# Attention loop: thin matmuls set among dense ones, a second buffer for the transposed input, and a new order of stages

### What is the reference?

```python
h = h + _L0_attn_ref(_layernorm(h, axis=-1), Wqk_w, Wqk_b, Wv_w, Wv_b, Wo_w, Wo_b)

def _L0_attn_ref(x, Wqk_w, Wqk_b, Wv_w, Wv_b, Wo_w, Wo_b):
    H, HEAD_DIM, E = 8, 128, 16
    qk = (x @ Wqk_w.T + Wqk_b).reshape(b, n, H, E, 2)
    q = jnp.transpose(qk[..., 0], (0, 2, 1, 3))
    k = jnp.transpose(qk[..., 1], (0, 2, 1, 3))
    v = jnp.transpose((x @ Wv_w.T + Wv_b).reshape(b, n, H, E), (0, 2, 1, 3))
    attn = jax.nn.softmax(jnp.einsum('bhqd,bhkd->bhqk', q, k), axis=-1) / HEAD_DIM ** 0.5
    out = jnp.einsum('bhsl,bhlv->bhsv', attn, v)
    return jnp.transpose(out, (0, 2, 1, 3)).reshape(b, n, H * E) @ Wo_w.T + Wo_b
```

### What does the change do?

The list of stages is reordered on SyncE, TensorE, ScalarE and VectorE. On TensorE the key and value projections become two stages (the key copies on ScalarE now wait for `qkr`, signalled after the key projection), the weighted values are cut into two halves, and the output projection into its bias matmuls, which now come first, and two halves. The transposed input gets two buffers, in `room`, and its transpose may run one image further ahead (the count in `qkv` starts at 2). The reload of the input for the residual is moved from offset 0 to offset -1, and the input's first load stands first in SyncE's list.

```diff
--- before.py
+++ after.py
@@ -621,7 +621,6 @@
         ones = sb("ones", [P, 1])
         xl = sb("xl", [P, D])
         xT = sb("xT", [P, KT, P])
-        pair16 = xT[:].rearrange("p a b -> p (a b)").bitcast(F16).rearrange("p (k a b) -> p k a b", k=2, a=KT)
         eo, kus, kb = sb("eo", [P, 2]), sb("kus", [P, 2]), sb("kb", [P, 2])
         bo3, ones3 = sb("bo3", [3, D], BF16), sb("ones3", [3, P], BF16)
         wpair = sb("wpair", [P, 2, 2, KT, P], F16)
@@ -654,7 +653,7 @@
             prologue = {"qc": scores[:, 0, 0:1], "kc": scores[:, 1, 0:1], "vc": scores[:, 4, :],
                         "crow": small[:, 0:2 * P + 2 * HEADS], "U": y[:, 0:KT * 2 * HEADS]}
             xh, xlow = xp[:, 0:D], xp[:, D:2 * D]
-            xTh, xTl = pair16[:, 0], pair16[:, 1]
+            xT16 = [w["room"][:, k, :].bitcast(F16).rearrange("p (k a b) -> p k a b", k=2, a=KT) for k in range(2)]
             free = w["wqkv"][:].rearrange("p j t k -> p (j t k)")
             PK = HEADS * KEYS
             p = [free[:, i * PK:(i + 1) * PK].rearrange("p (h k) -> p h k", h=HEADS) for i in range(2)]
@@ -736,12 +735,12 @@
                         sp.wait_ge(s["ones16"], 1)
                         sp.wait_ge(s["xh"], b + 1)
                         sp.wait_ge(s["qkv"], b + 1)
-                        sp.dma_start_transpose(xTh, xh).then_inc(s["xTh"], 16)
+                        sp.dma_start_transpose(xT16[k][:, 0], xh).then_inc(s["xTh"], 16)
 
                     def turn_l(b, turn, k):
                         sp.wait_ge(s["ones16"], 1)
                         sp.wait_ge(s["xlow"], b + 1)
-                        sp.dma_start_transpose(xTl, xlow).then_inc(s["xTl"], 16)
+                        sp.dma_start_transpose(xT16[k][:, 1], xlow).then_inc(s["xTl"], 16)
 
                     def store(b, turn, k):
                         sp.wait_ge(s["x1"], b + 1)
@@ -751,7 +750,7 @@
                         sp.wait_ge(s["xl1l"], b + 1)
                         sp.dma_start(dram["xp"][b], room[:, 8 + k % 2, :].bitcast(F16)).then_inc(s[f"paired{k % 2}"], 16)
                     sp.dma_start(bo8, dram["bo"].rearrange("(t k) -> t k", k=P)).then_inc(s["bo8"], 16)
-                    pipeline(sp, [(store_pair, -5), (load, 3), (turn_h, 1), (turn_l, 1), (store, -3), (reload, 0),
+                    pipeline(sp, [(load, 3), (store_pair, -5), (turn_h, 1), (turn_l, 1), (store, -3), (reload, -1),
                                   (ffn_in, 0), (bias_rows, 0), (quant_out, -1), (quant_in, 1)], 8, 28)
                     sp.dma_start(bo[:], dram["bo"].partition_broadcast(P)).then_inc(s["bo"], 16)
                     sp.wait_ge(s["bo"], 16)
@@ -764,7 +763,8 @@
 
                 @block.tensor
                 def _(pe):
-                    def column(b, j):
+                    def column(b, j, k):
+                        xTh, xTl = xT16[k][:, 0], xT16[k][:, 1]
                         out = qkv[:, j, :] if j < 2 else vnew
                         for kt in range(KT):
                             for part in range(2):
@@ -784,15 +784,17 @@
                             pe.wait_ge(s["wlow"], 1)
                         after(pe, s["qk"], b)
                         after(pe, s["mean"], b - 4)
-                        column(b, 0)
-
-                    def project_kv(b, turn, k):
-                        column(b, 1)
+                        column(b, 0, k)
+
+                    def project_k(b, turn, k):
+                        column(b, 1, k).then_inc(s["qkr"], 1)
+
+                    def project_v(b, turn, k):
                         after(pe, s["kv"], b)
                         after(pe, s["o2"], b - 1)
                         if isinstance(b, int) and b == 0:
                             pe.wait_ge(s["wlow"], 2)
-                        column(b, 2).then_inc(s["qkv"], 1)
+                        column(b, 2, k).then_inc(s["qkv"], 1)
 
                     def turn_p(b, turn, k):
                         pe.wait_ge(s["p"], b + 1)
@@ -819,14 +821,20 @@
                         pe.wait_ge(s["s0"], b + 1)
                         pairs(b, 1)
 
-                    def values(b, turn, k):
-                        pe.wait_ge(s["pT"], b + 1)
-                        pe.wait_ge(s["kv"], capped(b + 2))
-                        for h in range(HEADS):
+                    def values(b, part):
+                        for h in range(4 * part, 4 * part + 4):
                             last = pe.matmul(small[:, h * (HD + 1):(h + 1) * (HD + 1)], pT[:, h, :],
                                              vall[:, bass.ds(b, 1), :, h].rearrange("p a e -> p (a e)"),
                                              start=True, stop=True)
-                        last.then_inc(s["pv"], 1)
+                        return last
+
+                    def values_a(b, turn, k):
+                        pe.wait_ge(s["pT"], b + 1)
+                        pe.wait_ge(s["kv"], capped(b + 2))
+                        values(b, 0)
+
+                    def values_b(b, turn, k):
+                        values(b, 1).then_inc(s["pv"], 1)
 
                     def mean_x(b, turn, k):
                         pe.wait_ge(s["xl1l"], b + 1)
@@ -843,18 +851,26 @@
                         after(pe, s["x1"], b)
                         pe.transpose(y[:, 0:P], ao[:], ident[:]).then_inc(s["aot"], 1)
 
-                    def out_project(b, turn, k):
+                    def out_bias(b, turn, k):
                         pe.wait_ge(s["aoTl"], b + 1)
                         if isinstance(b, int) and b == 0:
                             pe.wait_ge(s["wlow"], 3)
                             pe.wait_ge(s["bo3"], 48)
                         for half in range(2):
                             cols = slice(half * 512, half * 512 + 512)
-                            pe.matmul(y[:, cols], aoTh[:], wop[:, 0, cols], start=True, stop=False)
-                            pe.matmul(y[:, cols], aoTh[:], wop[:, 1, cols], start=False, stop=False)
-                            pe.matmul(y[:, cols], aoTl[:], wop[:, 0, cols], start=False, stop=False)
-                            last = pe.matmul(y[:, cols], ones3[:], bo3[:, cols], start=False, stop=True)
-                        last.then_inc(s["y"], 1)
+                            pe.matmul(y[:, cols], ones3[:], bo3[:, cols], start=True, stop=False)
+
+                    def out_half(half):
+                        cols = slice(half * 512, half * 512 + 512)
+                        pe.matmul(y[:, cols], aoTh[:], wop[:, 0, cols], start=False, stop=False)
+                        pe.matmul(y[:, cols], aoTh[:], wop[:, 1, cols], start=False, stop=False)
+                        return pe.matmul(y[:, cols], aoTl[:], wop[:, 0, cols], start=False, stop=True)
+
+                    def out_a(b, turn, k):
+                        out_half(0)
+
+                    def out_b(b, turn, k):
+                        out_half(1).then_inc(s["y"], 1)
                     cT = w["class_xT"]
                     for j, name in enumerate(("wq", "wk")):
                         for kt in range(KT):
@@ -872,8 +888,9 @@
                             last = pe.matmul(prologue["U"].rearrange("p (t c h) -> p t c h", t=KT, c=2)[:, kt, c, :],
                                              flat[:, kt * P:(kt + 1) * P], both[:, c, :], start=True, stop=True)
                     last.then_inc(s["U"], 1)
-                    pipeline(pe, [(project_q, 0), (turn_o, -2), (project_kv, 0), (turn_p, -1), (out_project, -2), (score0, 0),
-                                  (mean_x, -4), (score1, 0), (values, -1)], 8, 28)
+                    pipeline(pe, [(project_q, 0), (project_k, 0), (turn_o, -2), (turn_p, -1), (score0, 0), (mean_x, -4),
+                                  (out_bias, -2), (project_v, 0), (score1, 0), (out_a, -2), (values_a, -1), (out_b, -2),
+                                  (values_b, -1)], 8, 28)
 
                 @block.scalar
                 def _(act):
@@ -908,7 +925,7 @@
                         act.activation(aoTh[:], y[:, 0:P], ACT.Copy).then_inc(s["aoTh"], 1)
 
                     def keys(b, turn, k):
-                        act.wait_ge(s["qkv"], b + 2)
+                        act.wait_ge(s["qkr"], b + 1)
                         after(act, s["s1"], b)
                         act.activation(qT[:], qkv[:, 0, :], ACT.Identity, bias=bqk[:, 0:1], scale=unscale[:])
                         for parity in range(2):
@@ -940,8 +957,8 @@
                     act.activation(wvp[:, 0, :, 0:P], w["wqkv"][:, 2], ACT.Copy, scale=wscale[:, 0:1]).then_inc(s["whi"], 1)
                     act.activation(wop[:, 0], w["wo"], ACT.Copy, scale=wscale[:, 0:1]).then_inc(s["whi"], 1)
                     act.wait_ge(s["consts"], 1)
-                    pipeline(act, [(high_1, -4), (exps, -1), (o_out, -2), (keys, 0), (norm_x, 2), (p_out, -1), (norm_1, -3),
-                                   (high, 2), (integers, 0), (sizes, -5)], 8, 28)
```

(10 more changed lines are left out.)

### What does the profiler show before the change?

One profiled execution on the slowest core, in us unless ns is written; L12 is line 12 of the kernel. 1 busy time (PEld: TensorE's weight loads), 2 busy tenths in 40 slices (PEclk: granted clock), 3 DMA queues, 4 the chain that ended last, 5 costly groups with the idle time before them and its releaser, 6 DMA issues. The chain is left out here.

```text
span 1911.3 us, 36419 instructions
## 1 busy us (share of the span) xinstructions
PE 1689.9 (88%) x13774; PEld 1132.7 (59%) x13835; DVE 1439.4 (75%) x3038; ACT 812.8 (43%) x1339; POOL 199.3 (10%) x416
## 2 busy tenths in 40 slices
PE   2587989799999958899999999999999999999842
PEld 1476878688788836555555555556565555555411
DVE  7999766788888745368778787878787878787754
ACT  6699456576677753022323232323232322323210
POOL 1000012223323210000000000000000000000000
PEclk8788977788898856999999999999999999999976
DMA  1255579778787744432424242424243333333210
GB/s 47 65 139 128 127 214 247 232 229 232 233 238 226 207 139 90 103 69 62 105 58 104 60 104 61 104 61 99 66 88 77 85 80 78 87 74 93 48 41 14
DMA packets 353725, 220.58 MB, mean 115 GB/s; under 512 B 299873, under 2 KB 321649, under 8 KB 353649
## 3 DMA queue, kind: packets, MB, share of 16 engines
q1 hardware_dynamic: 353344, 219.42, 45.1%
q10 hardware_dynamic: 304, 0.13, 0.1%
HBM read 76.56 MB, written 71.64 MB: 78 GB/s over the span
## 5 line engine op out<-in xcount | busy, mean ns | idle before, releaser
L1782 ACT ACTIVATE tw_q<-tw_yb 128x1024 bf16<-128x1024 f32 x32 | 33.8, 1057 | 430.5 <-DVE tw_yb L1523 430.5
L1631 PE MATMUL tw_h<-w_quant,tw_qT 128*128 128x512 bf16 x482 | 112.6, 387 | 17.2 <-DMA tw_qT<-tw_q 10.2
L1794 POOL TENSOR_TENSOR tw_s<-tw_v,tw_mhalf 128x1 f32<-128x1 f32 x32 | 48.6, 1520 | 757.6 <-DVE tw_v L1534 757.6
L1699 PE MATMUL tw_h<-w_quant,tw_q2T 128*128 128x512 bf16 x481 | 111.4, 385 | 12.0 <-DMA tw_q2T<-tw_q 10.3
L773 PE MATMUL at_qkv<-at_xT,at_wpair 128*128 128x128 f16 x1024 | 100.6, 276 | 23.0 <-DVE at_mean L1162 21.5
L773 PEld LDWEIGHTS at_qkv<-at_xT,at_wpair 128*128 128x128 f16 x1024 | 94.6, 132 | 25.3 <-issue 20.1
L1754 ACT ACTIVATE tw_hb<-tw_hb 128x1024 f32<-128x1024 f32 x32 | 33.8, 1057 | 156.8 <-DVE tw_hb L1884 156.8
L256 PE MATMUL tok_out<-w_ffn,tok_g 128*128 128x256 f32 x192 | 65.6, 427 | 38.8 <-DVE w_ffn L404 20.8
L1631 PEld LDWEIGHTS tw_h<-w_quant,tw_qT 128*128 128x128 bf16 x512 | 50.4, 99 | 79.4 <-DMA tw_qT<-tw_q 17.9
L1620 PE MATMUL tw_y<-w_ffn,tw_xT 128*128 128x512 f16 x256 | 97.3, 380 | 0.0
L1621 PE MATMUL tw_y<-w_ffn,tw_xT 128*128 128x512 f16 x256 | 97.3, 380 | 0.0
(11 more groups left out here) (575 smaller groups left out, 5025.0 us busy)
## 6 DMA issues: line engine op xcount, KB each, us to landing
w_quant<-x_scratch SPq DMA_DIRECT2D x64, 512.0 KB, 4.5
x_scratch<-tok_st SPq DMA_DIRECT2D x64, 256.0 KB, 4.3
x_scratch<-w_quant SPq DMA_DIRECT2D x32, 512.0 KB, 2.9
xp_scratch<-w_quant SPq DMA_DIRECT2D x32, 512.0 KB, 4.4
tw_x<-x_scratch SPq DMA_DIRECT2D x32, 512.0 KB, 4.6
out<-tw_ob SPq DMA_DIRECT2D x32, 512.0 KB, 5.2
w_ffn<-in_L_ffn_w SPq DMA_DIRECT2D x32, 256.0 KB, 4.3
w_ffn<-in_L_ffn_W_org SPq DMA_DIRECT2D x8, 512.0 KB, 5.4
```

Source lines behind the costliest of these rows:

```text
L1631: last = pe.matmul(h[:, cols], qT[:, kt, :], w["w1"][:, kt, cols], start=(kt == 0), stop=(kt == KT - 1))
L1699: last = pe.matmul(h[:, cols], q2T[:, kt, :], w["w3"][:, kt, cols], start=(kt == 0), stop=(kt == KT - 1))
```

### How fast was the old version?

| | |
|---|---|
| time, median of 3 runs | 1917.15 us (1914.91 to 1921.87) |
| the profiled execution: time / span | 1913.09 us / 1911.3 us |
| TensorE busy in the span | 1689.9 us (88%), mean granted clock 0.902 |
| VectorE busy in the span | 1439.4 us (75%) |
| ScalarE busy in the span | 812.8 us (43%) |
| DMA, mean over the span | 115 GB/s |

### Did it help?

Run time went down by 2.7%.

The changed kernel takes 1866.44 us (median of 4 runs, 1860.71 to 1868.88) against 1916.2 us before (4 runs): a ratio of 0.973, with a 95% interval of 0.9698 to 0.9763. The profiled execution took 1860.71 us, with a span of 1859.0 us against 1911.3 us.

The account below looks back on a forecast made before the run. The prediction took TensorE as full in the attention loop (38 of 40 us busy); 1.1 us by about 27 steps is 30 us, plus a few in the early steps, giving 1886 us from 1916.2, range 1864 to 1911.

Parts of the forecast that it names:

- The forecast gain: Attention loop: a step of 11.8 us instead of 12.9, about 27 steps, 30 us, plus a few in the early steps.
- the early steps: Early attention steps, where weight loads fill the DMA queues: a few us gained beyond the 30 us.
- the broken-up run of thin matmuls: TensorE in the attention loop: dense projections between nearly 4 us of scores, means and values; clock expected near 0.95.
- The waits for the means and the input load: Attention loop: most of TensorE's 21.5 us for the means and VectorE's 40.2 us for the input load go.
- VectorE as the next limit: Attention loop: VectorE needs 10.7 to 11.4 us a step and becomes the next limit.
- The feared way to a slower time: Bias matmuls stall 1.6 us a step, no clock gain: 32 times 0.5 us net, 1933 us; slower: 0.08.

### Why was the prediction right, and where it was short?

**The direction and the range were right; the size was too small.** Forecast were 1886 us, 1864 to 1911, and the kernel took 1866.44 us, near the low end. The clock was put near 0.95 and came to 1.00. The forecast gain was 1.1 us a step for 27 steps and a few microseconds in the early steps. Measured were 1.56 us a step in sixteen later steps (206.6 to 181.6 us) and 24.5 us in the first ten.

**The main cause is TensorE's clock, and it is held by the whole set of orders, not by the mixing of thin and dense matmuls alone.** In sixteen steps of the attention loop after its first ten the granted clock rose from 0.86 to 1.00, TensorE's busy time fell from 198.59 to 174.20 us, and its idle time stayed (8.0 and 7.4 us): 24.4 of the 25.0 us gained are faster matmuls. In these steps of the kernel before, the clock fell to 1.2 GHz eleven times; in the changed kernel it did not fall. The Trainium skill, "TensorE: Matmul & The Clock Gate", section "HAM oscillation — how this bites in real kernels", puts the cost of low-clock time at half of it; an estimate by the Trainium skill is 28.9 us for the kernel before (a mean clock of 0.86 over 206.6 us is 57.8 us at the lower level of 1.2 GHz). The trace's 24.4 us is somewhat less; in the stretches at the lower level TensorE was idle for 4.3 us, which explains a part of the difference.

**What the prediction did not see is that the parts pay only together.** It added them up: the broken-up run of thin matmuls (scores, column means, weighted values) was to bring the clock back, and the second buffer and the other engines' lists were to take waits away. With TensorE's new order alone on the kernel before, the time rose to 1967.1 us: between 300 and 640 us VectorE waited 80.1 us for the later value projection, and ScalarE 96.2 us for the single transposed buffer. Of the two it is not the buffer that cost the time there, for the changed kernel with only the former lists put back on the other engines has both buffers and took 1965.6 us. Taking only the second buffer away from the changed kernel gave 1986.51 us, taking only TensorE's order away 1922.2 us. No part stands without the others: 56 to 120 us are lost when one is missing, more than the 50 us that all of them gain. The second buffer alone and the new lists alone were not timed on the kernel before.

**Thin work does lower the clock, even without a wait.** In the kernel before, two successive steps with no idle time of TensorE took 13.9 us each at a clock of 0.75; it fell while the weighted values ran, at the end of the run of scores, means and values. Of the eleven falls in sixteen steps there, eight came 9 us or more after TensorE's last wait, and three at a wait for the means. The step that followed the two took 11.3 us at 1.00, so a given run need not bring the clock down. With the thin work put back into one run, but with lists that keep the waits about as short as in the changed kernel (0.54 us a step against 0.46), the clock was 0.92 and the time 1882.77 us, 16 us of the gain lost. That kernel does not show the thin run by itself, since seven of its eight falls came in steps with a wait of 0.90 us or more. The same page of the Trainium skill, section "Part 1: The HAM clock gate (the \"warmup\" mystery)", lets the clock follow how busy the engine has lately been; the records of the two steps show the engine busy throughout, and still the clock at its lower level for half of the time, so a busy record is not by itself what the Trainium skill calls busy.

**Waiting lowers it as well.** With thin and dense matmuls alternating, but in an order in which the weighted values waited 1.42 us, and the bias matmuls 0.63 us, in every second step, the clock was 0.82 and the time 1914.75 us. It fell in each of the eight steps with these waits and stayed at 1.00 in the steps between from the time it had risen again. A step there was idle for 0.56 us longer than in the changed kernel, but 2.24 us longer in all; the other 1.68 us are slower matmuls. The section "A second HAM failure mode: psum-queue depth-cycling" of that page of the Trainium skill tells of such an effect, short idle times between groups of matmuls that let the clock swing; this trace agrees.

**The waits for the means and the input load went, as forecast.** TensorE's 21.5 us for the means became none, VectorE's 40.2 us for the input load became 4.1 us. But idle time of TensorE in the sixteen steps fell by only 0.6 us in all, so what these steps gained came by way of the clock and not by the length of waits removed.

**VectorE as the next limit was right.** It was put at 10.7 to 11.4 us a step; it is busy for 172.80 of 181.6 us, 10.8 us a step of 11.35. TensorE is as full (174.20 us), but in these sixteen steps VectorE waited for only 2.2 us in all and TensorE for 7.0, so VectorE sets the pace. With the clock at its full level TensorE itself has only 0.46 us a step to spare. No run here tries a shorter list on VectorE.

**The early steps were the other term too small.** "A few" microseconds were forecast where 24.5 came. There the transfers went from 237 to 276 GB/s and the DMA share from 0.87 to 1.07, TensorE's idle time fell by 8.3 us and its busy time by 16.2 us at a clock of 0.92 instead of 0.78. The second buffer is needed for it: with one buffer these ten steps took 162.6 us instead of 125.4. With TensorE's former order they took 139.1 us, so order and buffer both have a share; it was not split further.

**The feared way to a slower time did not come.** The bias matmuls, which now stand early and wait for the low half of the attention output, waited 2.2 us in all between 300 and 640 us, not the 1.6 us a step that was feared. In the changed kernel with one buffer, that wait was 9.5 us in 16, small beside ScalarE's 140.0 us for the buffer.

### What carries over to other kernels?

Orders of stages on several engines are one design: judge them together, since here the changed kernel with any one of three parts taken out was no faster than the kernel before, and TensorE's part put in alone made it slower by 50 us. On TensorE count a wait at more than its length: here 0.56 us of added idle time a step went with 1.68 us of slower matmuls. Where the granted clock is under 1.00 in a stretch in which TensorE looks busy, compare busy time for the same matmuls, not shares, and look for runs of thin matmuls as well as for waits.

### What did the runs show of the hardware that was not expected?

The clock fell to its lower level (1.2 GHz) in a stretch where the records show TensorE busy for 27.80 of 27.80 us, during runs of narrow or fp32 matmuls; a busy record does not mean that the clock is kept. The DMA transposes took longer in the changed kernel, a median of 5.8 us from issue to landing instead of 3.9 between 262 and 386 us, where the DMA queues' share rose from 88% to 107%. ScalarE's waits for them grew only from 12.0 to 17.7 us between 300 and 640 us, and the kernel is faster all the same.
